# Attention layer on one core: head rows interleaved by fewer transfers, and new orders of work on every engine

**Trace summary.** The page is one execution under the profiler, slowest core; times in us unless marked ns, Lnnn a source line. Parts: engine busy times, 40 slices in busy tenths (PEclk is TensorE's granted clock), DMA queues, the critical chain, the costliest instruction groups (busy, mean ns, idle before and its releaser), DMA issues.

```text
span 335.7 us, 6148 instructions
## 1 busy us (share of the span) xinstructions
PE 233.5 (70%) x2526; PEld 178.8 (53%) x2526; DVE 144.0 (43%) x264; ACT 102.6 (31%) x146; POOL 91.2 (27%) x146
## 2 busy tenths in 40 slices
PE   4742952677497679765976697569856887759643
PEld 1632830664386468635864586358535654537432
DVE  1540735275275536543655376428531433011111
ACT  2522001434324431442144316411621332332111
POOL 3020101035009301830093019202710350054020
PEclk9985875599987958795889699959795758575675
DMA  8810010001000110011001100100020001000000
GB/s 282 257 34 31 8 47 9 4 16 51 3 2 12 50 40 0 14 45 42 2 11 45 43 0 18 55 27 2 22 75 4 0 2 34 1 0 2 31 0 32
DMA packets 11307, 11.34 MB, mean 34 GB/s; under 512 B 1808, under 2 KB 10896, under 8 KB 11280
## 3 DMA queue, kind: packets, MB, share of 16 engines
q1 hardware_dynamic: 10992, 10.17, 9.2%
q10 hardware_dynamic: 288, 0.79, 0.7%
HBM read 4.53 MB, written 2.10 MB: 20 GB/s over the span
## 4 chain that ended last, share of the span: by engine, by line
PE 42%; SPq 18%; POOL 11%; issue 9%; DVE 9%; DMA 6%; ACT 4%; POOLq 0%; ACTq 0%
SPq L220 13%; PE score_ps L639 9%; PE c_ps L748 6%; PE scoret_ps L651 6%; SPq L227 4%; DMA q_t<-max_t 4%; PE c_ps L567 3%; PE pv_ps L722 3%; PE score_ps L630 3%; POOL probs L281 3%; DVE neg_max L491 3%; PE a_ps L608 3%; DVE stats L450 2%; PE a_ps L609 2%; POOL x_bias L296 2%
## 5 line engine op out<-in xcount | busy, mean ns | idle before, releaser
L491 DVE TENSOR_REDUCE neg_max<-score_ps 128x4 f32<-128x1024 f32 (+1 forms) x48 | 58.6, 1221 | 64.5 <-PE score_ps L639 64.5
L362 ACT ACTIVATE probs<-scoret_ps 128x1024 f32<-128x1024 f32 x48 | 49.1, 1024 | 93.5 <-PE scoret_ps L651 93.5
L651 PE MATMUL scoret_ps<-q_t,k_t 23*128 23x256 f32 (+1 forms) x512 | 69.0, 409 | 4.0 <-DMA q_t<-max_t 2.7
L639 PE MATMUL score_ps<-k_t,q_t 22*128 22x256 f32 (+1 forms) x512 | 66.6, 399 | 0.0
L281 POOL TENSOR_SCALAR_AFFINE_SELECT probs<-probs 128x512 f32<-128x512 f32 (+1 forms) x48 | 37.4, 787 | 52.0 <-ACT probs L362 51.9
L651 PEld LDWEIGHTS scoret_ps<-q_t,k_t 23*128 23x128 f32 x512 | 47.4, 234 | 6.5 <-DMA q_t<-max_t 3.0
L630 PE MATMUL score_ps<-mask_bf,shift_bf 32*128 32x64 bf16 (+1 forms) x384 | 18.4, 223 | 44.0 <-DMA q_t<-max_t 21.3
L639 PEld LDWEIGHTS score_ps<-k_t,q_t 22*128 22x128 f32 x512 | 46.6, 237 | 0.3
L248 POOL TENSOR_SCALAR rstd<-mean_var 128x2 f32<-128x2 f32 x16 | 3.1, 191 | 158.1 <-DVE mean_var L453 158.1
L630 PEld LDWEIGHTS score_ps<-mask_bf,shift_bf 32*128 32x128 bf16 x384 | 11.1, 103 | 55.2 <-issue 26.9
L722 PE MATMUL pv_ps<-probs,v 128*32 128x128 f32 (+1 forms) x512 | 32.8, 383 | 5.7 <-POOL probs L281 5.7
(11 more groups left out here) (79 smaller groups left out, 355.1 us busy)
## 6 DMA issues: line engine op xcount, KB each, us to landing
xs<-in_L_attn_x SPq DMA_DIRECT2D x8, 256.0 KB, 8.4
q_t<-roped SPq DMA_DIRECT2D x64, 32.0 KB
k_t<-roped SPq DMA_DIRECT2D x64, 32.0 KB
out_y<-xs SPq DMA_DIRECT2D x8, 256.0 KB, 2.2
const<-in_consts SPq DMA_DIRECT2D x1, 832.0 KB, 6.8
wqkv<-in_w_qkv ACTq DMA_DIRECT2D x2, 384.0 KB, 4.9
q_t<-max_t SPq DMA_DIRECT2D x32, 4.0 KB
wf<-in_w_f SPq DMA_DIRECT2D x1, 256.0 KB, 6.8
```

The costliest lines, as they stand in the source:

```text
L362: nc.scalar.activation(probs[m // THIRDS][:, m % THIRDS], scoret_ps[:], ACT.Exp).then_inc(exp_done, 1)
L491: nc.vector.tensor_reduce(neg_max[:, t, first:first + 2, heads.start:heads.stop], score_ps[:].rearrange("p g (h k) -> p g h k", k=keys), A ...
L639: made = mm(score_ps[:, gg, i * keys:(i + 1) * keys], q_t[a % SLOTS][rows, u, t * P:(t + 1) * P], k_t[a % SLOTS][rows, u, 0:keys], start=F ...
L651: made = mm(scoret_ps[:, gg, i * width:(i + 1) * width], k_t[b % SLOTS][rows, u, t * P:(t + 1) * P], q_t[b % SLOTS][rows, u, t * P:S], sta ...
```

**Starting point.**

| | before |
| --- | --- |
| time, median of 2 runs | 336.62 us |
| the profiled execution | 337.57 us, span 335.7 us |
| granted TensorE clock, mean | 0.773 of full speed |
| TensorE matmul busy | 233.5 us (70%) |
| VectorE busy | 144.0 us (43%) |
| ScalarE busy | 102.6 us (31%) |
| GpSimd busy | 91.2 us (27%) |
| chain that ended last | PE 42%, SyncE's queue 18%, POOL 11%, issue 9%, DVE 9%, DMA 6%, ACT 4% |
| of it, L220 (q and k rows) and L227 (maxima) | 13% and 4% of the span |
| issues of q and k rows | 64 and 64, of 32 KB |
| issues of maxima | 32, of 4 KB |

**Task.**

```python
h = layernorm(x)
qkv = h @ w_qkv + b_qkv             # 16 heads of 16 features each
q, k = rope(q), rope(k)             # each feature is combined with that of the other half head
logits = q @ k.T / 4                # causal, 256 x 256 for each head
x = x + softmax(logits) @ v @ w_o + b_o
h2 = layernorm(x)
scale = mean(abs(w_f))
w_t = clip(round(w_f / scale), -1, 1)
out = x + h2 @ (w_t * scale).T + b_f
```

**Change tried.** Where the eight rows of each half head went to one block of partitions in each group, they go to every fourth partition, half 0 to partitions 0, 4, 8, ... and half 1 to 1, 5, 9, .... One transfer then covers a half of q or of k for all four groups: 4 transfers of 128 KB a sequence instead of 16 of 32 KB. The constant rows move to partitions 2 above a multiple of four, and the row of maxima to the last partition of a group (31), so that a group's contraction spans 31 or 32 rows instead of 22 or 23; the rows between hold zeros. The maxima of a sequence move with one transfer of 16 KB instead of four of 4 KB. The order of steps in a turn is another one on each engine, and steps of one sequence are spread over more turns of the loops. The numbers of the waits follow the number of transfers (those hunks are cut). The number of row slots (3) and the single transfer of constants are in both kernels.

```diff
--- before.py
+++ after.py
@@ -20,8 +20,8 @@
 HALF = HD // 2
 ROWS = 32
 STRIPS = P // ROWS
-MASK_ROW = HD
-MAX_ROW = HD + 2 * (STRIPS - 1)
+STEP = ROWS // HALF
+MAX_ROW = ROWS - 1
 Q = H // 4
 G = H // 4
 VW = 32
@@ -44,6 +44,11 @@
 
     if 0 <= n < B:
         step(n, *args)
+
+
+def pair(a, b, step, *args):
+
+    step(a, b, *args)
 
 
 def once(now, step, *args):
@@ -176,7 +181,7 @@
         xn2h_made, xn2l_made = sem("xn2h_made"), sem("xn2l_made")
         ffn_ps, y_made, y_out = sem("ffn_ps"), sem("y_made"), sem("y_out")
 
-        TURNS = B + 3
+        TURNS = B + 5
 
         def score_third(m):
 
@@ -214,29 +219,22 @@
                 if z < SLOTS:
                     wait(sp, rows_filled, 2 * (z + 1))
                 wait(sp, scoret_done, SESSIONS * (z - SLOTS + 1))
-                for g in range(4):
-                    for e in range(2):
-                        row = ROWS * g + HALF * e
-                        sp.dma_start((q_t, k_t)[j][z % SLOTS][row:row + HALF, :, :],
-                                     roped[ROWS * g:ROWS * (g + 1), j, e, :]).then_inc(qk_in[z % SLOTS], 16)
+                for e in range(2):
+                    sp.dma_start((q_t, k_t)[j][z % SLOTS][e:P:STEP, :, :], roped[:, j, e, :]).then_inc(qk_in[z % SLOTS], 16)
 
             def move_maxima(b):
                 wait(sp, maxt_made, b + 1)
-                for g in range(4):
-                    row = ROWS * g + MAX_ROW
-                    sp.dma_start(q_t[b % SLOTS][row:row + 1, :, :], max_t[Q * g:Q * (g + 1), :]
-                                 ).then_inc(max_rows[b % SLOTS], 16)
+                sp.dma_start(q_t[b % SLOTS][MAX_ROW:P:ROWS, :, :], max_t[:]).then_inc(max_rows[b % SLOTS], 16)
 
             def store(c):
                 wait(sp, y_made, c + 1)
                 sp.dma_start(out[c].rearrange("(t p) d -> p t d", p=P), xs[:, c]).then_inc(y_out, 16)
 
             for turn in range(TURNS):
-                z, a, b, c = turn, turn - 1, turn - 2, turn - 3
-                do(b, move_maxima)
-                do(z, spread_rows, 0)
-                do(z, spread_rows, 1)
-                do(c, store)
+                do(turn - 4, store)
+                do(turn, spread_rows, 0)
+                do(turn, spread_rows, 1)
+                do(turn - 1, move_maxima)
             sp.wait_ge(y_out, 16 * B)
 
         @block.gpsimd
...
@@ -296,19 +294,18 @@
                 nc.gpsimd.tensor_tensor(x2_bias[:], x2[:], spread(linear_bias[:, 1], 1, T), ALU.add).then_inc(x2_bias_made, 1)
 
             for turn in range(TURNS):
-                z, a, b, c = turn, turn - 1, turn - 2, turn - 3
-                do(z, deviation)
+                do(turn - 1, deviation)
+                do(turn - 4, causal, 0)
+                do(turn - 4, causal, 1)
+                do(turn - 4, causal, 2)
                 once(turn == 0, fill_constants)
-                do(c, deviation2)
-                do(b, causal, 0)
-                do(c, add_bias2)
-                do(b, causal, 1)
-                do(z, rope_sum, 0)
-                do(b, causal, 2)
-                do(b, causal, 3)
-                do(b, add_bias)
-                do(b, causal, 4)
-                do(b, causal, 5)
+                do(turn - 5, deviation2)
+                do(turn - 2, rope_sum, 0)
+                do(turn - 4, causal, 3)
+                do(turn - 5, add_bias2)
+                do(turn - 4, causal, 4)
+                do(turn - 4, causal, 5)
+                do(turn - 4, add_bias)
 
         @block.scalar
         def _(act):
...
@@ -378,26 +375,25 @@
                 nc.scalar.copy(xn2_h[:].rearrange("p c s -> p (c s)"), c_ps[:]).then_inc(xn2h_made, 1)
 
             for turn in range(TURNS):
-                z, a, b, c = turn, turn - 1, turn - 2, turn - 3
+                do(turn - 2, v_copy)
+                do(turn - 3, exps, 0)
                 once(turn == 0, high_weights, 0)
-                do(z, first_normalise)
-                do(c, o_copy, 1)
-                do(b, max_t_copy)
+                do(turn - 4, attn_t_copy)
+                do(turn - 3, exps, 1)
+                do(turn - 3, exps, 2)
+                do(turn - 3, exps, 3)
+                do(turn - 4, second_normalise)
                 once(turn == 0, high_weights, 1)
-                do(z, xn_high)
+                do(turn, first_normalise)
+                do(turn - 3, exps, 4)
+                do(turn - 3, o_copy, 0)
+                do(turn - 4, xn2_high)
                 once(turn == 0, high_weights, 2)
+                do(turn - 3, exps, 5)
+                do(turn - 2, max_t_copy)
                 once(turn < SLOTS, fill_rows, turn)
-                do(b, exps, 0)
-                do(c, attn_t_copy)
-                do(b, exps, 1)
-                do(z, v_copy)
-                do(b, exps, 2)
-                do(c, second_normalise)
-                do(b, exps, 3)
-                do(c, xn2_high)
-                do(b, exps, 4)
-                do(b, o_copy, 0)
-                do(b, exps, 5)
+                do(turn - 3, o_copy, 1)
+                do(turn, xn_high)
 
         @block.vector
         def _(dve):
...
@@ -529,33 +525,32 @@
                                                ALU.add).then_inc(y_made, 1)
 
             for turn in range(TURNS):
-                z, a, b, c = turn, turn - 1, turn - 2, turn - 3
-                do(z, first_statistics)
+                do(turn - 2, maxima, 0)
+                do(turn, first_statistics)
+                do(turn - 2, maxima, 1)
+                do(turn - 1, rope_products, 0)
+                do(turn - 4, residual)
+                do(turn - 2, maxima, 2)
+                do(turn - 4, second_statistics)
+                do(turn - 2, maxima, 3)
                 once(turn == 0, low_weights, 0)
+                do(turn - 1, rope_products, 1)
+                do(turn - 2, maxima, 4)
                 once(turn == 0, low_weights, 1)
-                do(c, normalise_attention, 0)
-                do(c, normalise_attention, 1)
-                do(z, xn_low)
+                do(turn - 1, rope_sum, 1)
+                once(turn == 1, add_attn_bias)
+                once(turn == 0, bias_columns)
+                once(turn == 1, ternary_weights)
                 once(turn == 0, low_weights, 2)
+                do(turn - 4, xn2_low)
+                do(turn - 2, maxima, 5)
+                do(turn - 4, output)
+                once(turn == 0, masks)
+                do(turn - 3, normalise_attention, 0)
                 once(turn == 0, scale_bias)
-                once(turn == 0, masks)
-                do(a, maxima, 0)
-                do(z, rope_products, 0)
-                do(a, maxima, 1)
-                do(c, residual)
-                do(c, second_statistics)
-                do(z, rope_products, 1)
-                do(z, rope_sum, 1)
-                do(a, maxima, 2)
-                do(a, maxima, 3)
-                do(c, xn2_low)
-                do(a, maxima, 4)
-                do(c, output)
-                do(a, maxima, 5)
-                once(turn == 0, bias_columns)
+                do(turn - 3, normalise_attention, 1)
                 once(turn == 0, ternary_sum)
-                once(turn == 1, add_attn_bias)
-                once(turn == 1, ternary_weights)
+                do(turn, xn_low)
 
         @block.tensor
         def _(pe):
...
@@ -764,30 +759,29 @@
                 last.then_inc(ffn_ps, 1)
 
             for turn in range(TURNS):
-                z, a, b, c = turn, turn - 1, turn - 2, turn - 3
+                do(turn - 1, v_project)
+                do(turn - 4, xn2_transpose)
+                pair(turn - 2, turn - 3, session, 5)
+                do(turn - 3, values, 2)
+                do(turn - 4, ternary_linear)
+                do(turn - 2, maxima_transpose)
                 once(turn == 0, start_warm)
-                do(b, maxima_transpose)
-                do(c, values, 3)
-                do(c, o_transpose)
-                do(z, xn_transpose)
-                session(a, b, 0)
-                do(c, attn_transpose)
-                do(z, qk_project, 0)
-                session(a, b, 1)
-                do(c, attn_project)
-                do(z, qk_project, 1)
-                session(a, b, 2)
-                do(z, v_project)
-                session(a, b, 3)
-                do(b, values, 0)
-                do(c, xn2_transpose)
-                session(a, b, 4)
-                do(b, values, 1)
-                do(c, ternary_linear)
-                session(a, b, 5)
-                do(b, values, 2)
+                do(turn - 3, values, 3)
+                do(turn, xn_transpose)
+                do(turn - 3, o_transpose)
+                pair(turn - 1, turn - 2, session, 0)
+                do(turn - 3, attn_transpose)
+                do(turn, qk_project, 0)
+                pair(turn - 1, turn - 2, session, 1)
+                once(turn == 0, ternary_scale)
+                do(turn - 3, attn_project)
```

(19 more changed lines are left out.)

**Effect.** Change in run time: -30.4%.

The changed kernel takes 234.48 us, the median of 11 runs (231.57 to 237.02); the kernel before, run beside it, took 339.48 us, the median of 10 (333.26 to 345.33). The ratio is 0.696, 95% interval 0.688 to 0.704. That is faster than forecast: the predicted time was 288 us, 272 to 308.

A forecast was written before the change was run, and what follows sets the result against it. TensorE's work plus idle time was taken to bound each turn: 20.9 / 0.87 + 2 = 26 us. Nine turns (234), start (26) and tail (21) give span 281, time 283; 5 for an unseen wait makes 288 us, range 272 to 308.

The forecast's parts named there:

- Step 1: Idle time of TensorE in a middle turn: some 2 us expected to be left of 7.5 us, the landing mostly covered.
- Step 2: TensorE's granted clock in a middle turn: near 0.87 with fewer gaps, from 0.81, for 20.9 us of full-clock work.
- the turns: Nine intervals from the first session to the last sequence's end: 26 us each instead of 31.5, 234 us together.
- the start: Before the first session, 31.1 us: loses twelve issues, 8.5 us, pays some 3 for ScalarE's and VectorE's new first turn: 26.
- the tail: The last sequence's tail at the end of the run: claimed to stay at 21 us.
- some wait that I don't see: Reserve for an unnamed wait, at no stated place: adds 5 us to the time of 283 us.
- The issues: SyncE's queue: 4 issues instead of 16 and 1 instead of 4, taking away 8.5 us and 1.9 us a turn.
- The orders: Turn's end: normalisation moves ahead of the last session; product with v and two transposes mostly cover the landing; no separate size.
- The rival: TensorE's clock falls with denser work to 0.61: 34 us a turn, about 355 us; chance of any slower result 0.03.
- The longer contraction: TensorE's matmuls with more contraction rows: claimed to cost nothing, as matmuls go by columns.

**Why the prediction was too slow.**

**The main cause, and it was seen in kind but not in size.** The kernel is faster because TensorE no longer idles in each turn and so keeps its full clock. In a turn of the kernel before, 33.4 us long, TensorE stood idle for 7.5 us and ran at a mean clock of 0.81, so that 20.9 us of work took 25.9. In the kernel after, a turn is 21.1 us: the same work at clock 1.00, with 0.17 us idle. Nine such intervals from the first scores to the last sequence's end went from 31.5 to 21.5 us each and make 90.4 of the 100.4 us by which the span fell. The prediction found the bound, the gaps and the work of 20.9 us rightly and then multiplied by the wrong turn: 26 us.

**Step 1 that failed: "some 2 us of idle time a turn to be left".** 0.17 us are left. I took it as a reserve, with no row behind it. The reading under it was wrong too: the prediction said that the new orders put the product with v and two transposes between the maxima's transpose and session 0. They stand there in both kernels. In the kernel before, the product was over before the maxima were copied, and the transposes couldn't start, since ScalarE, in order, stood 2.74 us for the next sequence's deviation and normalised for 1.09 us before it copied the output, which the transposes need, and the maxima: the maxima were transposed at 181.36, and their copy began at 185.21, four issues of 2.49 us after that. In the kernel after, ScalarE copies the maxima as soon as they are transposed, one issue takes 0.57 us, and the product (0.8 us) and the transposes (0.6 and 1.1 us) run while the maxima travel. The trace before had a gap in the middle of the turn as well, which the prediction doesn't name: 1.69 us before session 3 of the scores, for an exponential that ScalarE makes after a copy of v that comes late. In intermediate kernels gaps of 1.7 to 2 us stayed in the middle of the turn; in the kernel after none is left there.

**Step 2 that failed: "with fewer gaps, a clock near 0.87".** The granted clock isn't a mean that creeps up as gaps go. In windows of 1 us it is 1.00 or 0.50, and mixed only where it changes. Around one turn of the kernel before (156 to 189 us) it was 1.00 from 163 to 173 us and from 177 to 186, and 0.50 in two stretches: from about 152.5 to 162.6, in and behind the gaps at the turn's end, and from 173 to 176.5, behind the gap of 1.69 us before session 3, although TensorE was busy all the time there:

```profile
174.00:175.00 1.00, 1.00 (x7) 0.68 (x4) 0.08 (x1) 0.00 (x0) 1.00 (x2) 0.50 0.10 33
```

With the fewer transfers alone the five middle turns already had 0.92 to 1.00, although gaps of 2.8 and 0.8 us stayed at a turn's end and 1.7 us in its middle. There the same gap of 1.69 us was followed by a fall to 0.50 in one turn and by none in the next, so the length of a gap alone doesn't settle it. Matmuls of zeros put into the gaps of the kernel before, with no wait removed, raised the clock of a turn from 0.81 to 0.89 and brought the time from 341.4 to 326.8 us. The Trainium skill ("TensorE: Matmul & The Clock Gate", What's actually happening) says that "the default state is throttled, and activity releases the throttle"; the trace agrees. 20.9 / 0.87 against 20.9 / 1.00 is 3.1 us a turn, the larger part of the 4.5 that the prediction missed.

**The sum of the misses.** 9 x (26 - 21.5) = 40.5 us for the turns; 2 for the start, 26 against 24.0; 3.2 for the tail, 21 against 17.8; and 5 for "some wait that I don't see", which wasn't there. 288 less these 50.7 is 237.3, and the profiled execution took 237.0, 2.5 above the median. The tail fell since the clock was higher in it, 0.75 against 0.58, so that TensorE was busy for 6.9 us of it instead of 10.0.

**The issues: right, and worth less and more than said.** The prediction subtracted 8.5 and 1.9 us of issues a turn. With the fewer transfers alone the kernel took 298.8 us, 43 us less, and the middle turns lost 5.3 us each on average, half of it idle time and half the low clock's. But with the new orders and the 20 old issues it took 308.7 us: in a shorter turn the issues end later than everything else, and TensorE stood 7 us before session 0. So neither half is the cause: 43 us from one, 33 from the other, 105 together. The Trainium skill ("Perfetto Trace Analysis", What "DMA-bound" means) counts the issuing engine's sequencer among the things that a kernel can be bound by; the 13.8 us of back-to-back issues in that run, while the 16 DMA engines were 8% busy, are such a case, though the transfers' own time wasn't it.

**The orders: right in kind, and not due to the move of the normalisation alone.** The prediction put the gain on moving the next sequence's normalisation out of the turn's end, and on the product and the transposes, which didn't move. With the normalisation's move alone, on top of the fewer transfers, the kernel took 283.8 us and a turn in the middle stayed at 27.3 us: 2 us of gaps went from the end to the middle, where TensorE now stood 1.95 us for maxima and 1.97 us for an exponential. With two more changes, in VectorE's and GpSimd's orders, it took 272.4 us, held in the middle by the copy of v that ScalarE makes ahead of an exponential, 1.69 us as in the kernel before. The other way round, the changed kernel with GpSimd's order set back alone took 280.4 us instead of 234.5, by 4.2 to 4.6 us of waiting for causal masks in each turn and a clock of 0.88. So the normalisation's move doesn't suffice and GpSimd's order can't be left out. How the last 38 us (272.4 to 234.5) fall to the orders of the four engines, TensorE's and ScalarE's above all, wasn't tried.

**The rival, that denser work lowers the clock, is refuted.** In five turns at 96 to 99% busy the granted clock was 1.00, where the forecast of 355 us wanted 0.61.

**The longer contraction costs nothing, as said.** The median matmul of the scores took 375 ns with 22 rows and 374 with 31, and the shortest 269 and 270; that of the transposed scores took 375 ns with 23 rows and 374 with 32.

**What to carry to other kernels.**

Where TensorE idles in a turn and its clock is low behind the gap, price the removal of the gap as the idle time plus all that the low clock cost, and take the busy time at full clock as what the turn may fall to; only then look for a wait that would stop short of it, and name its row. In a pipeline whose engines work in program order, check for every engine, the quiet ones too, which ready work stands behind a wait: a step of 1.3 us that waits 5 us for its input holds back all that is listed after it. Before a new order is credited with putting work into a wait, check in both orders what stands there, and what holds it back. Reordering and fewer transfers are to be judged together, since the shorter turn turns a queue of issues that was half hidden into the bound.

**What the runs showed that I had not expected.**

- Extra work made the kernel faster: 21 matmuls of zeros in each turn, 14.6 us less by the medians, ratio 0.961.
- With gaps of 2.8 and 0.8 us at the turn's end the clock was 1.00 in one turn and 0.93 in the next; with 2.8 and 3.1 us in the same places it was 0.81, and with one of 7 us 0.84.
- Behind a gap of only 1.69 us TensorE ran at a clock of 0.50 for some 3.5 us in the kernel before, fully busy; in the kernel with fewer transfers alone the same gap was followed by 0.50 in one turn and by 1.00 in the next.
- One transfer that reads 128 partitions of 1 KB costs SyncE no more to issue than one that reads 32: 0.59 us (1.18 for two) against 0.70 (5.62 for eight). The Trainium skill ("DMA: Bandwidth & Descriptors", Rules for kernel authors) advises one transfer of all 128 partitions over two to disjoint halves, since those share the same DMA engines; the runs agree with the advice, by the issue time. Whether the reason that it gives counts here too, no run shows.
- Moving a chain of statistics and normalisation off the end of a turn changed nothing in a turn in the middle (27.1 and 27.3 us).
